# Attention scores of two cross-attention layers: from spread queries over 128 rows to plain queries on 32-row strips, two heads issued together

**Trace summary.** The page is one execution under the profiler, slowest core; times in us unless marked ns, Lnnn a source line. Parts: engine busy times, 40 slices in busy tenths (PEclk is TensorE's granted clock), DMA queues, the critical chain, the costliest instruction groups (busy, mean ns, idle before and its releaser), DMA issues.

```text
span 1910.0 us, 32965 instructions
## 1 busy us (share of the span) xinstructions
PE 1807.9 (95%) x11366; PEld 1435.9 (75%) x11366; DVE 1005.6 (53%) x2287; ACT 733.3 (38%) x2351; POOL 337.3 (18%) x628
## 2 busy tenths in 40 slices
PE   7999999999689959999989999999999999999899
PEld 5888888888556648888866678888888888757566
DVE  4666666666534447777720155665665665412310
ACT  3444444444222225555532144444444444421211
POOL 0101111110100035455310011221221222010000
PEclk9999999999789979999999999999999999999899
DMA  3101011015131210000300000000000000000000
GB/s 82 36 21 41 24 38 41 21 41 183 38 95 64 65 31 16 14 16 16 127 1 4 5 5 9 5 5 9 5 5 9 6 7 4 1 1 1 1 20 20
DMA packets 42865, 53.95 MB, mean 28 GB/s; under 512 B 4576, under 2 KB 36048, under 8 KB 42448
## 3 DMA queue, kind: packets, MB, share of 16 engines
q1 hardware_dynamic: 39056, 43.97, 7.4%
q0 software_dynamic: 3072, 7.34, 1.2%
q10 hardware_dynamic: 576, 0.52, 0.1%
HBM read 39.77 MB, written 12.06 MB: 27 GB/s over the span
## 4 chain that ended last, share of the span: by engine, by line
PE 73%; issue 15%; POOL 7%; DVE 2%; DMA 1%; SPq 1%; ACT 0%; DVEq 0%; POOLq 0%; ACTq 0%
PE psum L268 19%; PE psum L310 14%; PE psum L288 8%; PE psum L1238 6%; PE psum L1219 6%; PE psum L340 3%; PE psum L807 3%; PE psum L330 3%; PE psum L776 3%; PE psum L318 2%; PE psum L1045 1%; PE psum L218 1%; POOL work L876 1%; PE psum L793 1%; PE psum L400 1%
## 5 line engine op out<-in xcount | busy, mean ns | idle before, releaser
L268 PE MATMUL psum<-work 128*112 128x375 f32 x1024 | 443.4, 515 | 0.0
L281 ACT ACTIVATE work<-psum,nmax 112x375 f32<-112x375 f32 x512 | 288.3, 570 | 288.7 <-DVE nmax L274 287.0
L310 PEld LDWEIGHTS psum<-work 125*112 125x112 f32 x3072 | 355.5, 179 | 26.1
L310 PE MATMUL psum<-work 125*112 125x16 f32 (+1 forms) x3072 | 352.0, 246 | 0.0
L288 PEld LDWEIGHTS psum<-const,work 112*125 112x125 f32 x1536 | 248.2, 189 | 134.7 <-issue 0.9
L274 DVE TENSOR_REDUCE nmax<-psum 112x2 f32<-112x750 f32 x256 | 239.5, 935 | 149.1 <-PE psum L268 148.2
L288 PE MATMUL psum<-const,work 112*125 112x112 f32 x1536 | 246.2, 269 | 0.0
L300 DVE COPY work<-psum 125x336 f32<-125x336 f32 x320 | 160.3, 501 | 79.7 <-PE psum L288 79.1
L268 PEld LDWEIGHTS psum<-work 128*112 128x112 f32 x1024 | 143.1, 179 | 1.7 <-ACT work L281 0.5
L952 ACT ACTIVATE work<-psum,nmax 112x112 f32<-112x112 f32 x256 | 87.6, 364 | 83.5 <-DVE nmax L944 83.5
L1238 PE MATMUL psum<-arena 128*112 128x256 f32 x512 | 113.2, 380 | 0.8 <-ACT arena L1228 0.6
(11 more groups left out here) (225 smaller groups left out, 2673.3 us busy)
## 6 DMA issues: line engine op xcount, KB each, us to landing
work<-slots_x SPq DMA_DIRECT2D x35, 128.0 KB, 2.0
slots_y<-work SPq DMA_DIRECT2D x35, 128.0 KB, 1.7
arena<-in_w1e SPq DMA_DIRECT2D x16, 256.0 KB, 3.4
arena<-in_w2e SPq DMA_DIRECT2D x16, 256.0 KB, 3.6
work<-in_ctxT SPq DMA_DIRECT2D x16, 187.5 KB, 2.4
work<-in_ctx SPq DMA_DIRECT2D x16, 187.5 KB
arena<-in_b1e SPq DMA_DIRECT2D x1, 2048.0 KB, 10.0
wa<-in_a_li SPq DMA_DIRECT2D x2, 1024.0 KB, 18.4
```

What stands on the lines that cost most here:

```text
L268: te.matmul(psS[0:S, h % 4, 0:L], self.Qb[:, c, g, :], self.KT[:, c, :], start=True, stop=True).then_inc(self.s.sem, 1)
L281: ae.activation(self.Pr[:, h % 4, :], psS[0:S, h % 4, 0:L], ACT.Exp, bias=nmax[:, h:h + 1], accum_out=sums[:, b * H + h:b * H + h + 1]).th ...
L310: ins = te.matmul(psO[0:S, h * dh:(h + 1) * dh], self.PT[:, h % 4, kb * S:(kb + 1) * S], self.V[:, kb, h * dh:(h + 1) * dh], start=kb == 0 ...
```

**Starting point.**

| | before |
|---|---|
| device time, median of 3 runs | 1911.24 us (1910.34 to 1912.75) |
| the profiled execution: its time, its span | 1911.84 us, 1910.0 us |
| TensorE matmul busy (PE) | 1807.9 us, 95% of the span |
| TensorE weight load busy (PEld, overlaps PE) | 1435.9 us, 75% |
| VectorE busy (DVE) | 1005.6 us, 53% |
| ScalarE busy (ACT) | 733.3 us, 38% |
| GpSimd busy (POOL) | 337.3 us, 18% |
| granted TensorE clock, mean | 0.973 of full speed |

**Reference program.**

```python
# layer 0, HEAD_DIM 16                                  (stage a0 of the kernel)
attn = jnp.einsum('bqhd,bkhd->bhqk', Q, K) * SCALE      # 112 x 375 per sequence and head
attn = jax.nn.softmax(attn, axis=-1)
O = jnp.einsum('bhqk,bkhd->bqhd', attn, V).reshape(B, xN, DIM)
...
# layer 1, second attention, D 32                       (stage a2 of the kernel)
a = jax.nn.softmax(jnp.einsum('bhsd,bhtd->bhst', q, k) * D ** (-0.5), axis=-1)
o = jnp.einsum('bhst,bhtd->bhsd', a, v)
```

**Patch.** Each chunk's queries are kept once (dh 32) or twice (dh 16, where two heads share a 32-row strip and the mask keeps one of them), scaled and otherwise plain. The scores of a head are a matmul over its 32-row strip alone: partitions 32q to 32q+31 of queries and keys. Heads are taken in an order in which neighbours lie on different strips, and at each even step the scores of two heads are issued one after the other, where before each step issued one. VectorE's maximum moves from the odd step to the even one, and ScalarE takes one exp a step, where before it took two at each odd step. Transposes and value products keep their steps.

```diff
-        mask0=(p[:, None] // 16 == np.arange(8)[None, :]) * (16.0 ** -0.5),
+        mask0=(p[:, None] // 16 % 2 == np.arange(2)[None, :]) * (16.0 ** -0.5),
         mask1=(p[:, None] // 32 == np.arange(4)[None, :]) * (32.0 ** -0.5),
+        mask2=np.full((P, 1), 32.0 ** -0.5),
...
+                self.halves = 32 // dh
...
-                    work, (P, self.chunks, self.G, S), (P, self.chunks, L), (LK, NK, HD), (S, 4, L), (LK, 4, NK * S),
+                    work, (P, self.chunks, self.halves, S), (P, self.chunks, L), (LK, NK, HD), (S, 4, L), (LK, 4, NK * S),
...
-            def scores(self, b, h):
-                c, g = divmod(h, self.G)
+            def head(self, n):
+                c, g = divmod(n, self.G)
+                half, quarter = divmod(g, 4)
+                return c * self.G + quarter * self.halves + half
+
+            def scores(self, b, n):
+                c, g = divmod(n, self.G)
+                half, quarter = divmod(g, 4)
+                rows_ = slice(32 * quarter, 32 * quarter + 32)
                 if g == 0:
                     self.q.wait_ge(te, b, c + 1)
                     self.kt.wait_ge(te, b, c + 1)
-                self.e.wait_ge(te, b, h + 1 - 4)
-                te.matmul(psS[0:S, h % 4, 0:L], self.Qb[:, c, g, :], self.KT[:, c, :],
+                self.e.wait_ge(te, b, n + 1 - 4)
+                te.matmul(psS[0:S, n % 4, 0:L], self.Qb[rows_, c, half, :], self.KT[rows_, c, :],
                           start=True, stop=True).then_inc(self.s.sem, 1)
...
-                              accum_out=sums[:, b * H + h:b * H + h + 1]).then_inc(self.e.sem, 1)
+                              accum_out=sums[:, at:at + 1]).then_inc(self.e.sem, 1)
...
-                    ins = te.matmul(psO[0:S, h * dh:(h + 1) * dh], self.PT[:, h % 4, kb * S:(kb + 1) * S],
-                                    self.V[:, kb, h * dh:(h + 1) * dh], start=kb == 0, stop=kb == NK - 1)
+                    ins = te.matmul(psO[0:S, own], self.PT[:, h % 4, kb * S:(kb + 1) * S],
+                                    self.V[:, kb, own], start=kb == 0, stop=kb == NK - 1)
...
-                ve.tensor_tensor(self.Qb[:, c, :, :], psM[:, 0:S].unsqueeze(1).broadcast_to([P, self.G, S]),
-                                 self.mask.unsqueeze(2).broadcast_to([P, self.G, S]), ALU.mult).then_inc(self.q.sem, 1)
+                ve.tensor_tensor(self.Qb[:, c, :, :], psM[:, 0:S].unsqueeze(1).broadcast_to([P, self.halves, S]),
+                                 self.mask.unsqueeze(2).broadcast_to([P, self.halves, S]), ALU.mult).then_inc(self.q.sem, 1)
...
                 for h in range(H):
-                    if live(it):
-                        x0.scores(it, h)
+                    if h % 2 == 0 and live(it):
+                        for n in range(h, h + 2):
+                            x0.scores(it, n)
...
-                    if h % 2 == 1 and live(it):
-                        x0.numerators(it, h - 1)
+                    if live(it):
                         x0.numerators(it, h)
...
-                    if h % 2 == 1 and live(it):
+                    if h % 2 == 0 and live(it):
                         x0.row_max(it, h // 2)
```

More of the change, by code:

```diff
@@ L277, in numerators @@
             def numerators(self, b, h):
+                at = b * H + self.head(h)
                 if h % 2 == 0:
@@ L308, in weigh_values @@
                     self.on.wait_ge(te, b - 1)
+                own = slice(self.head(h) * dh, (self.head(h) + 1) * dh)
                 for kb in range(NK):
-                    ins = te.matmul(psO[0:S, h * dh:(h + 1) * dh], self.PT[:, h % 4, kb * S:(kb + 1) * S],
-                                    self.V[:, kb, h * dh:(h + 1) * dh], start=kb == 0, stop=kb == NK - 1)
+                    ins = te.matmul(psO[0:S, own], self.PT[:, h % 4, kb * S:(kb + 1) * S],
+                                    self.V[:, kb, own], start=kb == 0, stop=kb == NK - 1)
                 ins.then_inc(self.pv.sem, 1)
@@ L1249, in program @@
         f_1 = FeedForward("f1", a1_li2, k["a1_li2_b"], a1_li3, ACT.Gelu, u_htv, add_f1)
-        x2 = Cross("a2", 32, wq2, wk2, wv2, k["mask1"], ctx_step=1, follows=x0)
+        x2 = Cross("a2", 32, wq2, wk2, wv2, k["mask2"], ctx_step=1, follows=x0)
         nE, nF, nG = (Norm(n, follows=old) for n, old in (("nE", nA), ("nF", nB), ("nG", nC)))
@@ L1370, in a2_tensor @@
                 for h in range(H):
-                    if live(it):
-                        x2.scores(it, h)
+                    if h % 2 == 0 and live(it):
+                        for n in range(h, h + 2):
+                            x2.scores(it, n)
                     b, g = x2.back(it, h, 4)
@@ L1449, in a2_scalar @@
                         x2.copy_keys(it + 1, 1)
-                    if h % 2 == 1 and live(it):
-                        x2.numerators(it, h - 1)
+                    if live(it):
                         x2.numerators(it, h)
```

**After the run.** Change in run time: +17.3%.

The changed kernel takes 2242.66 us (median of 4 runs, 2235.02 to 2248.02) against 1911.99 us: 1.1726 times the time before, 95% interval 1.1683 to 1.177. It is 331 us slower.

The account below looks back on a forecast made before the run. The prediction took TensorE to bound the kernel: 90 us hidden by overlap over 256 pairs, less some 10 us for switching between strips and full array, leaves about 80 us off 1911.99 us; forecast 1831 us, range 1775 to 1890.

Parts of the forecast that it names:

- the first sentence: Where the change acts, TensorE sets the time: busy 460 of 460 us in a0, 527 of 540 us in a2.
- the strongest way to the other side: Passes on different strips do not overlap; each pair pays about 0.1 us for changing strips, 26 us in all; slower 0.08.
- three passes of time for four: In a pair's scores, only the second head's first pass overlaps, hiding 0.35 us a pair, 90 us over 256 pairs.
- 10 us off: On TensorE, some 10 us subtracted from the gain for going from strips to the full array and back.
- my 80 us: Net gain forecast from overlapping the scores of head pairs on TensorE: 90 us less some 10 us, about 80 us.
- the spread of queries on VectorE: VectorE loses more than half of the 74 us for spreading queries, which was not on the path.

**Why the prediction was wrong.**

**Main cause.** I forecast 1831 us; the kernel takes 2243 us, because TensorE ran all of stage a0 (the cross-attention of layer 0) at 1.2 instead of 2.4 GHz. a0 went from 478.5 to 813.6 us in the profiled executions, which is 335 us more, as much as the whole kernel lost there (a2, the cross-attention of layer 1, became 6 us shorter). What keeps the clock low in a0 is that the scores, one of the larger parts of TensorE's time in that stage, use only a part of the array's rows at a time. Four runs show it. With the new order but full-row scores the kernel took 1929.75 us, at the clock of before. With two heads on 64 rows each, side by side, it took 1836.01 us, at the full clock. With 32-row pairs and full-row matmuls of no use added, a0 came back to a granted clock of 0.98 (340 us in its middle) and the kernel took 1975.75 us, 267 us less for more work. With 64-row heads issued one at a time it took 2587.37 us, at 0.50 in the middle of a0. The granted clock is told here as a share of 2.4 GHz.

**The step that failed** was the first sentence, by which TensorE sets the time at a granted clock of 1.00 and 0.99: I read the clock of the profile before as a property of the stage and costed every matmul, changed or not, by its duration there. In a0 the same three transposes then took 0.97 us instead of 0.48. The range (1775 to 1890 us) and the strongest way to the other side (no overlap and a switching cost, 1937 us) hold no term for the clock. TensorE was busy for 340 of 340 us in the middle of a0 at the lower clock, so busy time does not tell this danger. The Trainium skill, page "TensorE: Matmul & The Clock Gate", section "What's actually happening", says that the clock is set by how busy TensorE has lately been. The trace does not bear that out if busy means the busy time of the profile: it was 340 of 340 us at 1.2 GHz.

**It is not a missed start.** With sixteen matmuls of 128 by 512 ahead of the steady part the clock rose, and it fell again within 20 us of the last of them, while the strips ran; the kernel took 2233.13 us. In a2 the same 32-row pairs ran low for about 95 us and then held 2.4 GHz, and 64-row heads one at a time held it for most of a2, too. So part-row scores do not by themselves keep the clock low. a2 has more full-row projections per head (four chunks of queries, keys and values a sequence against two), which fits the run with work added, but that this is the difference was not tried by itself.

**That overlap exists was right, its size was not.** I took three passes of time for four, 0.35 us saved in each pair. All four passes overlap in two: at 2.4 GHz a pair takes 0.82 us to the next work, a single 32-row head 0.81 us, and two full-row heads 2 times 0.70 us, so 0.58 us are saved. Of that 0.07 us come with the pairing alone, since two full-row heads issued one behind the other take 1.33 us. The Trainium skill, page "TensorE: Matmul & The Clock Gate", section "Measured speedup vs the span model", says that packed matmuls span hardly more than one of them; the trace agrees, with 0.82 against 0.81 us.

**The cost of going between strips and the full array was too small.** I took 10 us off for it, a figure that no row stood behind. At the full clock the transposes behind a pair take 0.41 us instead of 0.32, and the value products ahead of one 0.62 us instead of 0.53: 0.18 us a pair, 46 us over 256 pairs. Another cost comes of the new order, which I had not priced: the odd step's transposes, which now stand behind value products and not behind scores, take 0.40 us instead of 0.32, with full-row scores as well. That is 0.26 us a pair in all. The net, 0.58 - 0.26 = 0.32 us, times 256 pairs is 82 us; with pairs of 64 rows 74 us were measured (1910.15 to 1836.01), and in a2 at the full clock a sequence of eight 32-row pairs took 32.8 instead of 35.5 us, 0.34 us a pair. So by these rows my 80 us would about have stood had the clock held, but by luck: two errors cancel.

**What was right and hardly mattered:** the spread of queries on VectorE fell from a median of 0.624 to 0.275 us. It was not quite off the path, as I had it: TensorE's matmuls waited 14 us for it before and 7 us after.

**What to carry to other kernels.**

Before work is moved to a part of the array, ask what it does to the clock of everything around it: here a gain of 0.3 us a pair stood against a stage that took 1.7 times as long (478.5 to 813.6 us). Pack matmuls so that those issued side by side fill the rows together (here two of 64 rows, 1836 us), not so that each is as small as it can be (two of 32 rows, 2243 us). And check the clock by the duration of a matmul whose shape did not change, since the granted clock of a stretch ahead of its first record (874 us in the changed kernel) is shown as full.

**What the runs showed of the hardware that I had not expected.**

- Added work made a kernel faster: matmuls without use, 97 us of them by their duration at 2.4 GHz, took 267 us off (2243 to 1976 us).
- In these rows weights for the full array are not loaded under matmuls of a strip. In a2 before the change, the load for the transposes (PEld) starts 0.31 us ahead of them, while the scores still run; after the change, in a0, both start together. In a2 at 2.4 GHz it is the same: the load starts at 1539.76 us, the transposes at 1539.77 us.

```profile
1405.73 0.86 PE L268 MATMUL psum<-work 128*112 128x375 f32 x2
1406.12 0.61 PEld L288 LDWEIGHTS psum<-const,work 112*125 112x125 f32 x3
1406.43 0.48 PE L288 MATMUL psum<-const,work 112*125 112x112 f32 x3
```
```profile
309.11 1.59 PE L277 MATMUL psum<-work 32*112 32x375 f32 x4
310.63 0.70 PEld L298 LDWEIGHTS psum<-const,work 112*125 112x125 f32 x3 [1.07 <-issue]
310.64 0.97 PE L298 MATMUL psum<-const,work 112*125 112x112 f32 x3
```

  The Trainium skill, page "TensorEngine Tiling (Array Packing)", section "Key Properties", says that changing the tiling mode drains TensorE. The 0.09 us more that the transposes behind a pair take at 2.4 GHz fit it.
- With 32-row heads one at a time, a kernel of 2718.13 us, the clock in a2 went up and down more than ten times between granted clocks of 1.00 and 0.50.
